# State-space scans: the input products of one channel block made by ScalarE on turned rows and turned back by TensorE

**Trace summary.** The page is one execution under the profiler, slowest core; times in us unless marked ns, Lnnn a source line. Parts: engine busy times, 40 slices in busy tenths (PEclk is TensorE's granted clock), DMA queues, the critical chain, the costliest instruction groups (busy, mean ns, idle before and its releaser), DMA issues. The chain is left out here.

```text
span 5072.4 us, 64132 instructions
## 1 busy us (share of the span) xinstructions
PE 4466.7 (88%) x22184; PEld 2861.5 (56%) x22184; DVE 3430.8 (68%) x7076; ACT 2131.3 (42%) x3982; POOL 2385.7 (47%) x1511
## 2 busy tenths in 40 slices
PE   7888899768888888788887899996998999999999
PEld 4555477533333333333333455795444799999998
DVE  4764422379899889899888332312895888888885
ACT  3565111145555555555555223333564233333332
POOL 3442500289999999999999000000122133322332
PEclk8998999889999999999998899998999899999999
DMA  2002223322222222222222000473001000000000
GB/s 74 1 1 98 79 91 118 113 79 70 67 70 70 67 70 71 67 70 70 69 68 67 18 1 7 169 265 125 1 1 54 36 5 3 5 5 5 5 5 5
DMA packets 153106, 287.15 MB, mean 57 GB/s; under 512 B 24441, under 2 KB 135024, under 8 KB 144206
## 3 DMA queue, kind: packets, MB, share of 16 engines
q1 hardware_dynamic: 144926, 263.59, 15.8%
q0 software_dynamic: 6656, 14.04, 0.9%
q10 hardware_dynamic: 1200, 5.42, 0.3%
HBM read 252.33 MB, written 33.42 MB: 56 GB/s over the span
## 5 line engine op out<-in xcount | busy, mean ns | idle before, releaser
L1726 PE MATMUL ssm_ps<-ssm_hc,net_ident 128*128 128x452 f32 x2048 | 958.4, 595 | 192.8 <-DVE ssm_hc L1982 106.2
L1908 POOL TENSOR_TENSOR ssm_dBu<-ssm_du,ssm_bc 128x904 f32<-128x904 f32 x512 | 1065.7, 2104 | 3.2 <-POOL ssm_du L1926 1.7
L1827 ACT ACTIVATE ssm_ps<-ssm_step,ssm_decay 128x448 f32<-128x448 f32 x1024 | 647.7, 636 | 649.3 <-DVE ssm_ps L1972 436.9
L1726 PEld LDWEIGHTS ssm_ps<-ssm_hc,net_ident 128*128 128x128 f32 x2048 | 391.5, 204 | 727.8 <-issue 345.9
L1972 DVE TENSOR_TENSOR_SCAN ssm_ps<-ssm_ps,ssm_dBu 128x452 f32<-128x452 f32 x512 | 565.0, 1104 | 132.0 <-POOL ssm_dBu L1908 45.6
L1972 DVE TENSOR_TENSOR_SCAN ssm_hs<-ssm_ps,ssm_dBu 128x452 f32<-128x452 f32 x512 | 551.5, 1077 | 41.3 <-ACT ssm_ps L1827 36.9
L1919 POOL TENSOR_TENSOR ssm_hc<-ssm_hs,ssm_bc 128x904 f32<-128x904 f32 x256 | 538.5, 2103 | 73.9 <-DVE ssm_hs L1972 73.8
L3121 POOL TENSOR_TENSOR peer_hid<-peer_hid,peer_weight 128x452 f32<-128x452 f32 x256 | 288.6, 1165 | 525.4 <-ACT peer_weight L3071 525.4
L2986 PE MATMUL peer_ps<-peer_xn,peer_down 128*128 128x226 f32 x2048 | 439.3, 361 | 0.0
L3052 PE MATMUL peer_ps<-peer_hid,peer_up 128*128 128x226 f32 x2048 | 398.8, 355 | 2.7 <-POOL peer_hid L3121 2.2
L3052 PEld LDWEIGHTS peer_ps<-peer_hid,peer_up 128*128 128x128 f32 x2048 | 388.4, 190 | 10.9 <-POOL peer_hid L3121 4.1
(11 more groups left out here) (426 smaller groups left out, 7616.0 us busy)
## 6 DMA issues: line engine op xcount, KB each, us to landing
ssm_bc<-ssm_rows SPq DMA_DIRECT2D x256, 452.0 KB, 3.6
l_ff_w<-in_l_ffn_w SPq DMA_DIRECT2D x64, 1024.0 KB, 6.7
moe_w_gu<-in_moe_gate_up SPq DMA_DIRECT2D x16, 704.0 KB
slots_in<-rt_zeros SPq DMA_DIRECT2D x17, 640.0 KB, 8.5
moe_rows_in<-slots_in SPq DMA_DIRECT2D x16, 512.0 KB
slots_out<-xp_rows_out SPq DMA_DIRECT2D x16, 512.0 KB
moe_w_dn<-in_moe_down SPq DMA_DIRECT2D x16, 384.0 KB
peer_down<-in_peer_down_t SPq DMA_DIRECT2D x1, 4096.0 KB, 16.4
```

What stands on the lines that cost most here:

```text
L1726: nc.tensor.matmul(Y_BANK[j][:, 0:GT], c["ident"][:, :], hc[:, q % 2, j, :], start=False, stop=(n == S - 1))\
L1827: nc.scalar.activation(rows(dA(i % 2))[:, :, lo:lo + N - 1], rows(step[hf.d][:, j, :])[:, :, lo:lo + N - 1], ACT.Exp, scale=decay[hf.d][:, ...
L1908: nc.gpsimd.tensor_tensor(dBu[:, q % 2, j:j + 2, :], du[hf.d][:, j:j + 2, :], bc[:, q % RING, 0:1, :].to_broadcast([P, 2, GT]), ALU.mult). ...
```

**Starting point.**

- time, median of 3 runs: 5075.53 us (5075.27 to 5078.72)
- profiled execution: time, span: 5074.06 us, 5072.4 us
- mean granted TensorE clock: 0.939 of full speed
- busy over the span: PE, VectorE, ScalarE, GpSimd: 4466.7, 3430.8, 2131.3, 2385.7 us
- state-space stage: about 1035 to 2725 us of the span

**Computes.**

```python
xh, z = jnp.split(x @ in_w.T, 2, axis=-1)          # 512 inner channels each
xc = silu(conv_b + sum(xp[:, k:k + L, :] * conv_w[:, k] for k in range(4)))
proj = xc @ xproj_w.T
dt, Bm, Cm = proj[..., :R], proj[..., R:R + 16], proj[..., R + 16:]
delta = softplus(dt @ dt_w.T + dt_b)
deltaA = exp(einsum('bld,dn->bldn', delta, -exp(A_log)))
deltaBu = einsum('bld,bln->bldn', delta * xc, Bm)
h = deltaA * h + deltaBu                            # step by step over the 113 tokens
y = einsum('bdn,bn->bd', h, Cm)
out = ((y + xc * D) * silu(z)) @ out_w.T
```

**Patch.** For channel block 3 and states 1 to 15 of a half, GpSimd makes no input product. Instead the step inputs `du` of that block and the rows B are turned once a half, so that tokens lie on the partitions (`duT`, `bT`). For each state ScalarE scales `duT` of each of the four sequences by a column of `bT` (four activations of 113 x 128), and TensorE turns the four results back (four transposes) into a PSUM bank, `T_BANK`, from which the scan reads them. This bank was `HS_BANK`: the states of blocks 2 and 3 now go to a tile in SBUF, `hs_late`, one buffer each. The decays of block 3 go to a tile in SBUF, `dA_late`, so that three buffers take turns instead of two. GpSimd keeps blocks 0 and 1 in one instruction and block 2 in one of half the width; for state 0 it makes block 3 as before, in an instruction of its own. `yz` shares the memory of `conv`, with two more waits.

```diff
@@ -1562,6 +1562,14 @@
 
     RATES, THROUGH = 29, (39, 41, 43, 45)
 
+    BT_MM, BT_OUT, DUT_MM, DUT_OUT = 48, 50, 1, 3
+
+    def turn_at(n):
+        return 6 if n == 1 else 50 if n == 12 else 4 * n + 1
+
+    def scale_at(n):
+        return (4, 4, 5, 5) if n == 1 else tuple(4 * n - 2 + b for b in range(4))
...
-        Y_BANK, A_BANK, HS_BANK, XZ = ps[0:4], ps[4:6], ps[6], ps[7]
+        Y_BANK, A_BANK, T_BANK, XZ = ps[0:4], ps[4:6], ps[6], ps[7]
...
-        dBu = st.sbuf("dBu", [P, 2, IB, GT])
+        LAST = IB - 1
+        dBu = st.sbuf("dBu", [P, 2, LAST, GT])
+        bT = st.sbuf("bT", [N, 2, GB, S])
+        duT = st.sbuf("duT", [N, GB, P])
+        scaledT = st.sbuf("scaledT", [P, 2, GB, P])
         hs = st.sbuf("hs", [P, 2, 2, GT])
+        hs_late = st.sbuf("hs_late", [P, 2, GT])
+        dA_late = st.sbuf("dA_late", [P, GT])
         hc = st.sbuf("hc", [P, 2, IB, GT])
-        yz = st.sbuf("yz", [P, IB, GT])
+        yz = conv
         landed = [st.sem(f"landed{i}") for i in range(RING)]
...
@@ -1607,13 +1623,29 @@
         def rows(ap):
             return ap.rearrange("p (b n) -> p b n", n=N)
 
-        def dA(k):
-            return A_BANK[k][:, 0:GT]
-
-        def starts(k, d):
+        def dA(i):
+
+            return dA_late[:, :] if i % IB == LAST else A_BANK[i % 2][:, 0:GT]
+
+        def starts(i, d):
 
             first = 0 if d == 0 else N - 1
-            return rows(dA(k))[:, :, first:first + 1]
+            return rows(dA(i))[:, :, first:first + 1]
+
+        def whole(hf, n):
+
+            return scaledT[:, 0, :, :].rearrange("p b d -> p (b d)")[:, 0:GT]
+
+        def terms(hf, n, j):
+
+            q = S * hf.r + n
+            if j < LAST:
+                return dBu[:, q % 2, j, :]
+            return whole(hf, n) if n == 0 else T_BANK[:, 0:GT]
+
+        def turned_before(hf, n):
+
+            return (S - 1) * hf.r + n
...
@@ -1725,6 +1757,38 @@
                             pe.wait_ge(s["hc_dve"], 2 * q + j - 1)
                         nc.tensor.matmul(Y_BANK[j][:, 0:GT], c["ident"][:, :], hc[:, q % 2, j, :], start=False, stop=(n == S - 1))\
                             .then_inc(s["y_pool"] if j < 2 else s["y_dve"], 1)
...
+                    def turn_in(hf, i):
+
...
+                        if hf.rec and i == DUT_MM:
+                            pe.wait_ge(s["du_done"], 2 * (hf.r + 1))
+                            pe.wait_ge(s["bT_done"], hf.r + 1)
+                            if hf.r:
+                                pe.wait_ge(s["scan_done"], SLOTS * hf.r)
+                            for b in range(GB):
+                                mm = nc.tensor.transpose(T_BANK[0:N, b * P:(b + 1) * P], du[hf.d][:, LAST, b * N:(b + 1) * N], c["ident"][:, :])
+                            mm.then_inc(s["duT_mm"], 1)
+
+                    def turn_terms(hf, n):
+
+                        at = turned_before(hf, n)
+                        pe.wait_ge(s["scan_done"], SLOTS * hf.r + IB * n)
+                        if n == 1:
+                            pe.wait_ge(s["duT_done"], hf.r + 1)
+                        if turn_at(n) == BT_OUT and hf.front:
+                            pe.wait_ge(s["bT_done"], hf.fronts + 1)
+                        for b in range(GB):
+                            pe.wait_ge(s["scaled_done"], GB * (at - 1) + b + 1)
+                            mm = nc.tensor.transpose(T_BANK[:, b * N:(b + 1) * N], scaledT[0:N, n % 2, b, :], c["ident"][0:N, 0:N])
+                        mm.then_inc(s["turned_mm"], 1)
...
@@ -1815,16 +1883,17 @@
                 def _(act):
                     def decays(hf, i):
                         n, j = i // IB, ORDER[i % IB]
-                        if i >= 2:
-                            act.wait_ge(s["scan_done"], SLOTS * hf.r + i - 1)
+                        behind = 4 if i % 2 else 2
+                        if i >= behind:
+                            act.wait_ge(s["scan_done"], SLOTS * hf.r + i - behind + 1)
                         else:
-                            act.wait_ge(s["starts_zero"], 2 * hf.r + i + 1)
+                            act.wait_ge(s["starts_zero"], 3 * hf.r + (3 if i == LAST else 2))
                         if hf.r == 0 and i == 0:
                             act.wait_ge(s["decay_done"], 2)
                         if n == 0 and hf.fronts:
                             act.wait_ge(s["step_done"], IB * (hf.fronts - 1) + j + 1)
                         lo = 1 if hf.d == 0 else 0
-                        nc.scalar.activation(rows(dA(i % 2))[:, :, lo:lo + N - 1],
+                        nc.scalar.activation(rows(dA(i))[:, :, lo:lo + N - 1],
                                              rows(step[hf.d][:, j, :])[:, :, lo:lo + N - 1], ACT.Exp,
                                              scale=decay[hf.d][:, j, n:n + 1]).then_inc(s["dA_done"], 1)
...
+                    def scaled_rows(hf, i):
+
...
+                        if i == DUT_OUT:
+                            act.wait_ge(s["duT_mm"], hf.r + 1)
+                            nc.scalar.activation(duT[:, :, :], T_BANK[0:N, 0:GB * P].rearrange("p (b d) -> p b d", b=GB), ACT.Copy)\
+                                .then_inc(s["duT_done"], 1)
+                        for n in range(1, S):
+                            for b in range(GB):
+                                if i != scale_at(n)[b]:
+                                    continue
+                                at = turned_before(hf, n)
+                                if b == 0:
+                                    if n == 1:
+                                        act.wait_ge(s["duT_done"], hf.r + 1)
+                                    if at > 2:
+                                        act.wait_ge(s["turned_mm"], at - 2)
+                                    if n == 2:
+                                        act.wait_ge(s["scan_done"], SLOTS * hf.r + IB)
+                                nc.scalar.activation(scaledT[0:N, n % 2, b, :], duT[:, b, :], ACT.Copy,
+                                                     scale=bT[:, hf.r % 2, b, n:n + 1]).then_inc(s["scaled_done"], 1)
...
@@ -1900,13 +1999,21 @@
                         q = S * hf.r + n
                         pool.wait_ge(landed[q % RING], 16 * (q // RING + 1))
                         if q >= 2:
-                            pool.wait_ge(s["scan_done"], IB * (q - 2) + AT[j + 1] + 1)
+                            pool.wait_ge(s["scan_done"], IB * (q - 2) + AT[min(j + 1, LAST - 1)] + 1)
                         if q == 0:
                             pool.wait_ge(mixed_done, B)
                         if n == 0 and hf.fronts:
                             pool.wait_ge(s["du_done"], 2 * (hf.fronts - 1) + j // 2 + 1)
-                        nc.gpsimd.tensor_tensor(dBu[:, q % 2, j:j + 2, :], du[hf.d][:, j:j + 2, :],
-                                                bc[:, q % RING, 0:1, :].to_broadcast([P, 2, GT]), ALU.mult).then_inc(s["dbu_done"], 1)
+                        source, row = du[hf.d], bc[:, q % RING, 0, :]
+                        if j == 0:
+                            nc.gpsimd.tensor_tensor(dBu[:, q % 2, 0:2, :], source[:, 0:2, :], bc[:, q % RING, 0:1, :].to_broadcast([P, 2, GT]),
+                                                    ALU.mult).then_inc(s["dbu_done"], 1)
+                            return
+                        nc.gpsimd.tensor_tensor(dBu[:, q % 2, 2, :], source[:, 2, :], row, ALU.mult).then_inc(s["dbu_done"], 1)
+                        if n == 0:
+                            if hf.r:
+                                pool.wait_ge(s["turned_mm"], turned_before(hf, 0))
+                            nc.gpsimd.tensor_tensor(whole(hf, 0), source[:, LAST, :], row, ALU.mult).then_inc(s["first_last"], 1)
...
@@ -1959,17 +2066,22 @@
                     def recur(hf, i):
                         n, j = i // IB, ORDER[i % IB]
                         q = S * hf.r + n
-                        dve.wait_ge(s["dbu_done"], 2 * q + j // 2 + 1)
+                        if j < LAST:
+                            dve.wait_ge(s["dbu_done"], 2 * q + j // 2 + 1)
+                        elif n:
+                            dve.wait_ge(s["turned_mm"], turned_before(hf, n))
+                        else:
+                            dve.wait_ge(s["first_last"], hf.r + 1)
                         dve.wait_ge(s["dA_done"], IB * q + i % IB + 1)
                         if j >= 2:
-                            state = HS_BANK[:, 0:GT]
-                            if 2 * q + j - 2 > 0:
-                                dve.wait_ge(s["hc_dve"], 2 * q + j - 2)
+                            state = hs_late[:, j - 2, :]
+                            if q:
+                                dve.wait_ge(s["hc_dve"], 2 * (q - 1) + j - 1)
                         else:
                             state = hs[:, q % 2, j, :]
                             if q >= 2:
                                 dve.wait_ge(s["hc_pool"], q - 1)
```

(48 more changed lines are left out.)

**Outcome.** The edit cost 1.6% of the run time.

The changed kernel takes 5153.13 us (median; 5142.84 to 5165.43) against 5073.98 us of the kernel before measured beside it: a ratio of 1.016, 95% interval 1.0146 to 1.0174, so 79 us slower. The forecast was 5240 us, 166 us more; the direction and the range held, but the added time is under half of that.

The account below looks back on a forecast made before the run. GpSimd bounds the scan stage before, VectorE after: 6.0 us of work plus 1.35 us of waits make 7.35 us a state against 6.7, 256 x 0.65 = 166 us more. Predicted 5240 us, range 5100 to 5400.

Parts of the forecast that it names:

- Who bounds the stage: Scan stage: GpSimd bounds it before, busy 190.70 of 200 us; with nothing else VectorE would be next, about 6.1 us a state.
- What GpSimd gains: Scan stage: in 240 states block 3 leaves GpSimd, which falls from 6.7 to about 5.3 us a state.
- meetings at random: VectorE's late output products meet GpSimd's 2.1 us products at random: mean wait 0.67 us, two per state 1.35 us.
- VectorE's idle time: Scan stage: VectorE needs 6.0 + 1.35 = 7.35 us a state against 6.7, 166 us more over 256 states.
- What the change would bring without the clash: Scan stage: with nothing else VectorE is next at about 6.1 us a state, the kernel about 150 us faster.
- The chain over ScalarE and TensorE: Scan stage: ScalarE and TensorE have room for their four small operations each per state; no time added.
- The other side: Products fall into GpSimd's gaps, wait 0.15 us each; state 6.4 us, kernel near 5000 us; chance of faster 0.13.
- the scans keep one source in a bank: VectorE's scans in the scan stage still read one source from a bank; no time added for them.

**Why the prediction had the direction right and the size wrong.**

**The cause.** The change makes the kernel slower, 5153 against 5074 us, because it moves the states of blocks 2 and 3 from a PSUM bank to SBUF. VectorE's output products of these states then read two SBUF tiles, and such an instruction and a GpSimd product that reads SBUF exclude each other. With this move alone made in the kernel before it took 5233 us; the changed kernel with a bank as the second source of these products (so with other numbers, the same amount of work) took 5013 us. So the clash costs the changed kernel about 140 us, and without it the change would make the kernel 57 us faster. The Trainium skill, page "SBUF — State Buffer", section "Who interferes with whom", states this rule: a VectorE instruction with two SBUF inputs contends with a GpSimd instruction that reads SBUF, and the ports that the two share are "an exclusive lock". The traces agree: of 512 late products 180 were held up in the changed kernel, and each ended one own duration, less 0.11 to 0.12 us, after GpSimd's end; in the kernel before, with one source in a bank, none took more than 629 ns.

**Who bounds the stage.** The prediction said GpSimd before, VectorE after. Right: in 1200 us of the stage VectorE's busy time went from 1077.41 to 1132.82 us, GpSimd's from 1139.11 to 1057.76 us.

**What GpSimd gains.** The prediction let GpSimd fall to about 5.3 us a state. It fell from 6.43 to 6.34 us only. The clash is paid on both sides: when VectorE's product is 0.02 us ahead, GpSimd's wide product takes 2.56 instead of 2.10 us. The prediction charged VectorE for each meeting and GpSimd for none. With the clash nearly gone (a bank as the second source of the late products) GpSimd was busy 5.65 us a state, still above the forecast: the product of half the width takes 1.13 us at the least here, and the 0.94 us that the prediction took are those of another product, `rw_act`, that reads one tile.

**The step that failed: meetings at random.** The prediction took VectorE's product to fall at random into GpSimd's cycle and to wait 0.67 us in the mean, twice a state, 1.35 us. Measured is a mean of 964 ns against 603: 0.36 us each, 0.72 us a state, about half of the term. How often was wrong, not how long: the prediction's sum has a product meet a running GpSimd product in 71% of cases ((2 x 2.1 + 1) / 7.3) and wait 0.94 us there; measured are 180 of 512, or 35%, and 1.03 us.

The two products of a state are not alike. Block 3's was held up 168 times of 256, 0.67 us in the mean over all, as forecast. Block 2's was held up 12 times, 0.06 us in the mean. It comes right behind the scan of block 1, whose end also releases GpSimd's output product: in 111 of 256 states that product started 0.15 to 0.16 us behind VectorE's, and it was GpSimd that waited. In 120 other states GpSimd's next input product started at most 0.08 us behind VectorE's and waited; in 101 of these GpSimd's instruction just before had itself waited for VectorE's late product before. The two engines then run in step. VectorE's late products start at 1826.20, 1828.71 and 1831.23 us, 2.5 us apart, which is a product and two scans; GpSimd's start at 1826.36, 1828.73 and 1831.24 us, for a wide product that has waited also takes about 2.5 us. So the clash itself sets who comes first the next time.

The order of the program is a part of it. With block 2's product moved behind the next scan, nothing else changed, it was held up 249 times of 256 and the kernel took 5387 us. That is slower than the 5240 us that random meetings gave, so the term could have erred either way. But the order alone does not settle it. With the same order block 2's product was held up 61 times when only the states had been moved to SBUF in the kernel before, and 116 times when block 3's product in the changed kernel got a bank as its second source. How such counts could be had before a run stays open. That block 3's mean comes out as the random one may be luck, since no run tests it.

**VectorE's idle time.** The prediction set a state to 6.0 + 1.35 = 7.35 us, VectorE's work with no gap. Measured: 6.79 us busy and 0.40 us idle, 7.19 us. Before there were 0.69 us idle a state. A gap of 0.40 us was left out, and it partly hid the oversized wait. (VectorE's work of 6.0 us is also rounded down from the 6.05 us that the prediction read itself; measured before are 6.08 us.) That 5240 us came within 2% of 5153 us is so in part luck. The added time per state is 7.19 less 6.77, 0.42 us instead of 0.65 us.

**What the change would bring without the clash.** The prediction said about 150 us faster. With a bank as the second source of the late products the changed kernel took 5013 us, 57 us faster. VectorE was then busy 6.07 us of a state, as forecast (6.1 us), but a state took 6.62 us, for VectorE was busy in only 1101.36 of 1200 us. Of the gaps over the whole stage 35.6 us were waits of its scans for TensorE's turned terms and 23.7 us for ScalarE's decays; for 45.0 us more, in 17 gaps, the profile shows no releaser. A lower bound of work alone was read as a time.

**The chain over ScalarE and TensorE** was given nothing, since both engines have room. They have, but the scan of block 3 still waited for the turned terms, 19.6 us in all in the changed kernel and 35.6 us with the clash nearly gone. That is small beside the 140 us of the clash, and not nothing.

**The other side.** The prediction's strongest way to a faster kernel let the products fall into GpSimd's gaps and wait 0.15 us each, near 5000 us. Block 2's product did wait less than that, 0.06 us, but by starting just ahead of GpSimd's and not in a gap, so that GpSimd waited; block 3's waited 0.67 us.

**What to carry to other kernels.**

Before a tile moves from PSUM to SBUF, look which VectorE instructions will then have two SBUF sources while GpSimd works, and price each meeting on both engines: the later one waits for the earlier to end. Do not take such meetings as random where semaphores tie the two engines: write down which event releases each of the two instructions, and put the shorter one right behind the event that releases the longer one. Here that order was worth 234 us of 5387 us. When one clash is removed, look again at the others, for every wait shifts the engine that waited: with a bank as the second source of block 3's product, block 2's was held up 116 times instead of 12.

**What was not expected of the hardware.**

- A scan with both sources in SBUF clashes too. The prediction said that the scans keep one source in a bank; in state 0 the scan of block 3 does not, as both its decays and its terms lie in SBUF. The mean of these 16 scans is 2426 ns, against 1087 ns with the terms in a bank: 21 us in all. Each of the 16 began inside a GpSimd product and ended 0.95 to 0.96 us after that product's end.

```profile
L2084 DVE TENSOR_TENSOR_SCAN ssm_hs_late<-ssm_dA_late,ssm_ps 128x452 f32<-128x452 f32 x240 | 261.0, 1087 | 19.8 <-PE ssm_ps L1790 19.6
L2084 DVE TENSOR_TENSOR_SCAN ssm_hs_late<-ssm_dA_late,ssm_scaledT 128x452 f32<-128x452 f32 x16 | 38.8, 2426 | 0.0
```

- With both sources in SBUF and no clash, the late product is as fast as with a bank: 595 ns at the least and 605 ns in the median, against 601 and 603 ns. The second SBUF source costs nothing of its own here; all of the loss is waiting.
